# A list scheduler's preferences, replaced by one number per row of work and kind of stage

**Profile.** One profiled execution on the slowest core, in us unless ns is written; L12 is line 12 of the kernel. 1 busy time (PEld: TensorE's weight loads), 2 busy tenths in 40 slices (PEclk: granted clock), 3 DMA queues, 4 the chain that ended last, 5 costly groups with the idle time before them and its releaser, 6 DMA issues.

```text
span 527.1 us, 8648 instructions; the slowest of 8 cores (519.7 to 527.1 us)
## 1 busy us (share of the span) xinstructions
PE 447.8 (85%) x2041; PEld 352.9 (67%) x2041; DVE 352.9 (67%) x881; ACT 354.6 (67%) x692; POOL 188.0 (36%) x186
## 2 busy tenths in 40 slices
PE   3648999477799996987898999999849999979896
PEld 3436778366688884766777767788636788748674
DVE  2787867844686786655545777866576876686773
ACT  2455888655868785776525588777735888856874
POOL 3254464411133343155101051544452344443242
PEclk9976999968989998996779899999969999999999
DMA  8940000000000005300000050000000000000000
GB/s 232 330 149 2 1 2 1 1 0 1 2 1 1 1 1 208 112 1 1 2 0 1 5 157 2 0 2 1 1 0 2 1 2 2 0 0 2 2 21 20
DMA packets 2785, 16.72 MB, mean 32 GB/s; under 512 B 305, under 2 KB 305, under 8 KB 1074
## 3 DMA queue, kind: packets, MB, share of 16 engines
q1 hardware_dynamic: 2738, 16.18, 9.6%
HBM read 15.65 MB, written 0.52 MB: 31 GB/s over the span
## 4 chain that ended last, share of the span: by engine, by line
PE 66%; DVE 12%; issue 9%; ACT 8%; POOL 2%; DMA 1%; DVEq 0%; POOLq 0%; ACTq 0%; SPq 0%
PE group_psum L888 7%; PE group_psum L1036 6%; PE group_psum L889 6%; PE group_psum L890 6%; PE group_psum L1038 6%; PE group_psum L1037 6%; PE group_psum L1273 4%; PE group_psum L917 3%; PE group_psum L1293 2%; DVE group_work L961 2%; PE group_psum L1279 2%; PE group_psum L531 2%; PE group_psum L1861 1%; PE group_psum L683 1%; PE group_psum L1266 1%
## 5 line engine op out<-in xcount | busy, mean ns | idle before, releaser
L994 POOL TENSOR_TENSOR group_hid_low<-group_work,group_hid_high 128x512 fp32r<-128x512 f32 x88 | 117.9, 1341 | 186.1 <-ACT group_hid_high L977 186.0
L961 DVE TENSOR_TENSOR group_work<-group_work,group_psum 128x512 f32<-128x512 f32 x176 | 117.0, 684 | 43.5 <-PE group_psum L917 22.4
L943 ACT ACTIVATE group_work<-group_psum,constants 128x512 f32<-128x512 f32 x176 | 119.2, 686 | 37.2 <-PE group_psum L1038 21.7
L977 ACT ACTIVATE group_hid_high<-group_work 128x512 fp32r<-128x512 f32 x176 | 108.1, 627 | 30.0 <-DVE group_work L961 29.2
L994 DVE TENSOR_TENSOR group_hid_low<-group_work,group_hid_high 128x512 fp32r<-128x512 f32 x88 | 65.5, 747 | 19.4 <-ACT group_hid_high L977 19.2
L888 PE MATMUL group_psum<-tokens_high,big_high 128*128 128x512 f32 x128 | 54.4, 425 | 2.3 <-ACT group_work L943 2.2
L1036 PE MATMUL group_psum<-group_hid_high,big_high 128*128 128x512 f32 x128 | 52.6, 411 | 3.7 <-DVE group_hid_low L994 3.0
L889 PE MATMUL group_psum<-tokens_low,big_high 128*128 128x512 f32 x128 | 52.7, 412 | 0.0
L890 PE MATMUL group_psum<-tokens_high,big_low 128*128 128x512 f32 x128 | 52.3, 409 | 0.0
L1038 PE MATMUL group_psum<-group_hid_high,big_low 128*128 128x512 f32 x128 | 50.8, 397 | 0.0
L1037 PE MATMUL group_psum<-group_hid_low,big_high 128*128 128x512 f32 x128 | 50.6, 395 | 0.0
(11 more groups left out here) (279 smaller groups left out, 901.5 us busy)
## 6 DMA issues: line engine op xcount, KB each, us to landing
big_raw<-in_experts SPq DMA_DIRECT2D x8, 1024.0 KB, 12.0
mid_raw<-in_lstm SPq DMA_DIRECT2D x2, 1024.0 KB, 23.0
mid_raw<-in_experts SPq DMA_DIRECT2D x2, 1024.0 KB, 8.2
small_raw<-in_experts SPq DMA_DIRECT2D x1, 1024.0 KB, 26.1
constants<-in_constants SPq DMA_DIRECT2D x1, 972.5 KB, 7.7
x_all<-in_x SPq DMA_DIRECT2D x2, 256.0 KB, 11.5
out<-x_all SPq DMA_DIRECT2D x2, 256.0 KB, 2.0
constants<-in_constants SPq DMA_DIRECT2D x1, 487.5 KB, 4.6
```

Of the source, the lines that this page charges most:

```text
L943: act.activation(mix.hidden(k), mix.side.up[k % mix.UPS][:, :], mix.layer.act, bias=self.chip.const(f"b1_{mix.layer.n}")[:, k:k + 1]).then ...
L961: dve.tensor_tensor(mix.hidden(k), mix.hidden(k), mix.side.spread[:, :], ALU.mult).then_inc(mix.scaled_ready, 1)
L977: act.activation(mix.halves(k)[0], mix.hidden(k), ACT.Copy).then_inc(mix.high_ready, 1)
L994: return engine.tensor_tensor(low, mix.hidden(k), high.bitcast(F32), ALU.subtract)
```

**Starting point.**

| | before |
|---|---|
| device time, median of 3 | 532.5 us (531.22 to 533.25) |
| profiled execution, its own time | 528.85 us |
| span in the trace, slowest core | 527.1 us (cores 519.7 to 527.1) |
| TensorE (PE) busy | 447.8 us, 85% |
| VectorE (DVE) busy | 352.9 us, 67% |
| ScalarE (ACT) busy | 354.6 us, 67% |
| GpSimd (POOL) busy | 188.0 us, 36% |
| chain that ended last | PE 66%, DVE 12%, issue 9%, ACT 8%, POOL 2%, DMA 1% |
| granted TensorE clock, mean of each core | 0.913 to 0.932 |

**Task.**

```python
x = x + _L0_gnn_ref(_layernorm(x), adj, ...)   # masked attention, softmax over 128 nodes
x = x + _L0_ffn_ref(_layernorm(x), ...)        # 8 experts, hidden 512, relu, top 2
x = x + _L1_gnn_ref(_layernorm(x), adj, ...)   # two graph convolutions, then LSTMs over windows of 1 to 4
x = x + _L1_ffn_ref(_layernorm(x), ...)        # 8 experts, hidden 128, gelu, top 2
x = x + _L2_gnn_ref(_layernorm(x), ..., adj, src, dst)  # attention over 256 edges, segment softmax
x = x + _L2_ffn_ref(_layernorm(x), ...)        # 16 experts, hidden 256, relu, top 2, layer norm
x = x + _L3_gnn_ref(_layernorm(x), ..., adj, ...)       # three hop matrices
x = x + _L3_ffn_ref(_layernorm(x), ...)        # 8 experts, hidden 256, gelu, top 2

# each mixture, with combine (tokens x experts) zero but for the top two:
for e in range(E):
    h = act(x @ W1[e] + b1[e])
    out = out + combine[:, e:e + 1] * (h @ W2[e] + b2[e])
```

**Change tried.** No operation, buffer, semaphore or transfer is changed. `YIELD`, the preference added to the modelled start, had one number per layer and side for chains and for mixtures, plus one per kind of stage. It now has one number for every pair of row and kind of stage. A lower number places the stage earlier. `DELAY`, the modelled time before which a row doesn't begin (or which it waits after the stage that it follows), and `GAP`, the modelled distance between ticks of a split, get values per row as well. The costs of the stages in the scheduler's own clock stay. The rule in `merged` is the same but for where the numbers come from.

```diff
--- before.py
+++ after.py
@@ -1923,19 +1923,43 @@
 
 
 
-YIELD = {"chains": [[0.15, 0.5], [-0.1, 0.0], [-0.25, -0.45], [-0.35, -0.3]],
-         "mixtures": [[0.25, -0.2], [-0.1, 0.0], [0.1, -0.3], [0.0, 0.25]],
-         "tables": 0.95, "biases": 1.35, "splits": [1.45, 1.45, 1.0, -0.05], "stages": {"Up": 0.0, "Down": 0.1, "Spread": -0.1, "Hid": 0.0, "Scale": 0.0, "High": 0.0, "Low": -0.1, "Norm": -0.6, "Routing": 0.0, "Attention": -0.1, "Lstm": 0.0, "Edges": 0.2, "Hops": -0.7, "Convolutions": 0.45, "Tail": -0.1, "AddHidden": 0.25}}
-DELAY = {"layer_one": 17.0, "tables": 0, "split2": 5.0, "split3": 64.0, "second": 24.0}
+YIELD = {"biases.OutputBiases": 2.014, "chain00.Attention": -0.115, "chain00.Norm": -1.769,
+         "chain00.Routing": -0.035, "chain01.Attention": 0.541, "chain01.Norm": -0.244, "chain01.Routing": 0.534,
+         "chain10.AddHidden": -0.16, "chain10.Convolutions": 0.074, "chain10.Lstm": -0.377, "chain10.Norm": -0.754,
+         "chain10.Routing": -0.211, "chain11.AddHidden": 0.303, "chain11.Convolutions": 0.509,
+         "chain11.Lstm": -0.156, "chain11.Norm": -1.078, "chain11.Routing": -0.49, "chain20.Edges": -0.247,
+         "chain20.Norm": 0.008, "chain20.Routing": -0.149, "chain21.Edges": -0.148, "chain21.Norm": -1.134,
+         "chain21.Routing": -1.191, "chain30.Hops": -1.611, "chain30.Norm": -1.229, "chain30.Routing": -0.436,
+         "chain31.Hops": -0.913, "chain31.Norm": -0.772, "chain31.Routing": -0.163, "hop_parts.HopParts": -1.093,
+         "layer_one.LayerOneTables": 0.883, "mix00.Down": 0.531, "mix00.Hid": 0.201, "mix00.High": 0.127,
+         "mix00.Low": -6.258, "mix00.Scale": -0.402, "mix00.Spread": 0.223, "mix00.Tail": 0.327, "mix00.Up": 0.369,
+         "mix01.Down": -0.058, "mix01.Hid": -0.098, "mix01.High": -0.232, "mix01.Low": -0.316,
+         "mix01.Scale": -0.175, "mix01.Spread": -0.379, "mix01.Tail": -0.257, "mix01.Up": -0.102,
+         "mix10.Down": -0.166, "mix10.Hid": -0.55, "mix10.High": -0.521, "mix10.Low": 0.395, "mix10.Scale": 0.352,
+         "mix10.Spread": -2.05, "mix10.Tail": -0.04, "mix10.Up": -0.456, "mix11.Down": -0.188, "mix11.Hid": 0.187,
+         "mix11.High": -0.767, "mix11.Low": -0.178, "mix11.Scale": -2.6, "mix11.Spread": -0.462,
+         "mix11.Tail": -0.802, "mix11.Up": -0.389, "mix20.Down": 0.403, "mix20.Hid": 0.021, "mix20.High": -0.439,
+         "mix20.Low": -0.064, "mix20.Scale": 0.219, "mix20.Spread": 0.024, "mix20.Tail": -0.128, "mix20.Up": 0.174,
+         "mix21.Down": -0.064, "mix21.Hid": 0.326, "mix21.High": -0.115, "mix21.Low": -0.216,
+         "mix21.Scale": -0.312, "mix21.Spread": -0.391, "mix21.Tail": 0.009, "mix21.Up": -0.186,
+         "mix30.Down": 0.666, "mix30.Hid": 0.41, "mix30.High": 0.284, "mix30.Low": -5.406, "mix30.Scale": 0.332,
+         "mix30.Spread": 0.075, "mix30.Tail": 1.198, "mix30.Up": 0.457, "mix31.Down": 0.388, "mix31.Hid": 0.448,
+         "mix31.High": 0.362, "mix31.Low": 1.18, "mix31.Scale": 1.083, "mix31.Spread": -1.121, "mix31.Tail": 6.363,
+         "mix31.Up": 0.383, "setup.Setup": -1.399, "split0.Split": 1.452, "split1.Split": 1.699,
+         "split2.Split": 1.207, "split3.Split": 0.473, "tables.EdgeTables": 0.517}
+DELAY = {"chain00": 1.71, "chain01": 20.25, "chain11": 1.34, "chain20": 1.26, "chain30": 6.45, "mix01": 0.44,
+         "mix10": 42.96, "mix11": 73.44, "mix21": 163.15, "mix30": 100.98, "mix31": 27.66, "layer_one": 21.18,
+         "split0": 3.36, "biases": 0.1, "split1": 42.06, "hop_parts": 97.26, "split2": 0.04, "split3": 53.12}
+GAP = {"split0": 0.8, "split1": 2.41, "split2": 1.89}
 
 
 class Row:
 
 
-    def __init__(self, stages, after=None, delay=0.0, gap=0.0, yields=0.0):
-        self.ticks, self.delay, self.gap, self.yields = ticks_of(*stages), delay, gap, yields
+    def __init__(self, name, stages, after=None):
+        self.name, self.ticks, self.delay, self.gap = name, ticks_of(*stages), DELAY.get(name, 0.0), GAP.get(name, 0.0)
         self.after = [after] if isinstance(after, tuple) else list(after or ())
-        self.at, self.clock = 0, 0.0 if after else delay
+        self.at, self.clock = 0, 0.0 if after else self.delay
 
 
 def merged(rows):
@@ -1957,7 +1981,7 @@
             if all(tick in ended for tick in needs):
                 ready = max([row.clock] + [ended[tick] + (row.delay if row.at == 0 and tick in row.after else 0.0) for tick in needs])
                 start = min([max(ready, free[engine]) for engine, _ in stage.costs(t) if engine.isupper()], default=ready)
-                rank = start + row.yields + YIELD["stages"].get(type(stage).__name__, 0.0)
+                rank = start + YIELD.get(f"{row.name}.{type(stage).__name__}", 0.0)
                 if best is None or rank < best[0]:
                     best = rank, start, ready, row
         if best is None:
@@ -2018,21 +2042,20 @@
                 mixture = Mixture(chip, routings[-1], splits[layer.n], mixtures[-GROUPS] if layer.n else None)
                 mixtures.append(mixture)
                 before[g] = [mixture.done]
-                chains.append(Row([norm, *stages, routing_norm, routings[-1]], ends[g],
-                                  DELAY["second"] if layer.n == 0 and g else 0.0, yields=YIELD["chains"][layer.n][g]))
-                parts += [Row([part], yields=YIELD["mixtures"][layer.n][g]) for part in [mixture.tail] + mixture.parts]
+                chains.append(Row(f"chain{layer.n}{g}", [norm, *stages, routing_norm, routings[-1]], ends[g]))
+                parts += [Row(f"mix{layer.n}{g}", [part]) for part in [mixture.tail] + mixture.parts]
                 ends[g] = mixture.tail, mixture.tail.ticks - 1
 
         first, second = mixtures[0], mixtures[1]
         order = merged(chains + parts + [
-            Row([setup], delay=3.0), Row([layer_one], delay=DELAY["layer_one"], yields=YIELD["biases"]),
-            Row([tables], (setup, 0), DELAY["tables"], yields=YIELD["tables"]),
-            Row([splits[0]], delay=10.0, gap=0.8, yields=YIELD["splits"][0]),
-            Row(biases, delay=9.0, yields=YIELD["biases"]),
-            Row([lstm_split, splits[1]], (first.up, 0), gap=1.5, yields=YIELD["splits"][1]),
-            Row([hop_parts], (tables, tables.ticks - 1)),
-            Row([splits[2]], [(mixture.down, mixture.K - 1) for mixture in (first, second)], DELAY["split2"], gap=1.5, yields=YIELD["splits"][2]),
-            Row([splits[3]], [(lstm, lstm.ticks - 1) for lstm in lstms], DELAY["split3"], gap=1.5, yields=YIELD["splits"][3])])
+            Row("setup", [setup]), Row("layer_one", [layer_one]),
+            Row("tables", [tables], (setup, 0)),
+            Row("split0", [splits[0]]),
+            Row("biases", biases),
+            Row("split1", [lstm_split, splits[1]], (first.up, 0)),
+            Row("hop_parts", [hop_parts], (tables, tables.ticks - 1)),
+            Row("split2", [splits[2]], [(mixture.down, mixture.K - 1) for mixture in (first, second)]),
+            Row("split3", [splits[3]], [(lstm, lstm.ticks - 1) for lstm in lstms])])
         with nc.Block() as block:
             @block.sync
             def _(sp):
```

**Estimate beforehand.** The prediction took TensorE to bound the kernel, busy for 447.8 of 527.0 us. Its terms summed as 532.5 - 4 - 7 - 1 + 3 = 523.5 us, in a range of 510 to 539 us.

**After the run.** Change in run time: -3.3%.

| | before | after |
|---|---|---|
| device time, median of 4 | 532.35 us (531.22 to 533.25) | 515.21 us (511.38 to 517.92) |
| ratio, with its 95% interval | | 0.967 (0.961 to 0.974) |
| profiled execution, its own time | 528.85 us | 515.18 us |
| span, slowest core | 527.1 us | 513.6 us |
| median span of the cores of either die | 526.0, 524.1 us | 511.2, 510.2 us |

A forecast was written before the change was run, and what follows sets the result against it.

The forecast's parts named there:

- the small holes: TensorE's idle time behind the first 60 us, about 55 us in all: an eighth of it, 7 us, counted as gain.
- That TensorE bounds: Whole kernel: TensorE busy 447.8 of 527.0 us; work stays, only its 79 us without work and lower-clock time can move.
- 4 us at the start: Before the first routing, side 0 waits 5.9 us alone; side 1's first chain begins sooner, 4 us gained.
- 1 us from the clock: TensorE's granted clock, 0.75 between 240 and 300 us, costs up to 15 us there; 1 us of gain counted.
- 3 us lost by the strong preference for Low: First and last layers (-6.3 and -5.4): a VectorE operation right behind a cast it must await, 3 us lost.
- The strongest other way: VectorE, held in order behind such Lows, starves TensorE; another 60 us stretch falls to clock 0.75, 15 us more, so 540 us.

**Why the prediction was right, and where its terms were not.**

The forecast was faster, 523.5 us in a range of 510 to 539; the kernel takes 515.2 us, 17.1 us less than 532.35. The mechanism was right (the work stays, TensorE's idle time shrinks), and the size was half of what came: 9 us forecast. That the time fell inside the range owes more to the width of 29 us than to the four terms, of which only that of the small holes was a large part of the gain.

**The main cause.** Two sides share TensorE, and each engine runs its instructions in a fixed order. The change places the handovers anew: where one side's mixture ends and the other's begins, the next mixture's first units stand ahead of the last units of the one that ends (side 1's layer 2 mixture begins behind 29 of side 0's 32 Downs, before behind all 32; side 0's layer 3 mixture behind 22 of side 1's 32, before behind 29), and, in layer 1, the ending side's last unit and Tail stand ahead of the rest of the other side's chain. TensorE's idle time fell from 79.2 to 64.3 us, with its busy time at 447.8 and 448.7 us; the largest single hole that went, at the handover from side 0's layer 2 mixture to side 1's, had 7.8 us idle before and 2.9 us after. The two halves of the order each gain, and the gains add up: with the new order from side 0's layer 2 mixture on alone the kernel took 523.3 us (8.6 us less), with it until there alone 521.7 us (10.2 us less).

**A handover's gain was kept only where the next one was placed for it.** This was not in the prediction, and it bears on the size. With the old order put back between side 0's layer 1 and layer 2 mixtures, so that the last layer 1 unit and Tail stand behind side 1's convolutions and the start of its first LSTM, the kernel took 522.7 us, 7.5 us more: three quarters of the first half's 10.2 us. The medians of the cores show the last unit's Down 8.0 us later, and side 0's next mixture 7.8 us later. The new order from side 0's layer 2 mixture until its layer 3 mixture took 533.7 us, no gain, though the first handover in it gained as in the new order; with the next handover new as well, 526.3 us. And with the new numbers of side 1's layer 1 mixture alone, which end it 3 us sooner, the kernel took 536.2 us, 0.8% more. So this part of the numbers doesn't pay alone, and a sum over them one by one would have missed it.

**Point by point.**

- That TensorE bounds, and that only its idle time and its clock can move: right.
- 4 us at the start, from the 5.9 us wait ahead of the first routing and an earlier second side: failed. That wait shrank to 3.2 us, but side 0's norm of layer 1 begins at 101.6 us after and 100.7 us before. The idle time of the first 60 us fell by 2.6 us, but by then the lead was gone: the start gave nothing that lasted.
- 7 us of the 55 us of small holes, an eighth: right in kind, mis-sized. That idle time fell from 55.4 to 43.1 us, 12.3 us. These holes weren't small and even: 4.9 us of it was one handover (7.8 us idle between 376 and 405 us before, 2.9 us between 373 and 403 us after). Counting an eighth of a sum, in place of going through the handovers, was the step that failed.
- 1 us from the clock: the clock did rise, but what that gave isn't shown. The stretch from 240 to 300 us rose from 0.75 to 0.86, and the dies' median granted clocks from 0.916 and 0.922 to 0.936 and 0.938. But TensorE's busy time didn't fall (445.0 and 445.3 us, medians over the cores). A low clock and holes stood together in some stretches (0.82 with 7.8 us idle in 29 us, at the handover before), but not in all: the first 30 us before had 15.1 us idle at 1.00. What the clock gave isn't seen apart from the holes.
- 3 us lost by the strong preference for Low: failed. TensorE's waits for a Low of VectorE or GpSimd were 4.1 us before (3.0 and 1.1) and 4.9 us after (2.7 and 2.2), less than a microsecond more. The step ahead of it was right: side 0's Lows of the first and last layers do stand directly behind their casts in the new order, where before most stood three or four ticks behind. But VectorE didn't lose by it: its waits for these casts, over all layers, fell from 19.2 to 16.8 us.
- The strongest other way, VectorE held up and another stretch at 0.75: didn't come. Its like exists: with the order new from side 0's layer 2 mixture on and changed back inside side 1's, the kernel took 546.3 us, with a clock of 0.74 from 400 to 440 us. Side 0's norm, hops and routing of layer 3, with none of side 1's units between, did it, not a Low.

**What stays open.** That the lost lead in the layer 1 stretch begins at side 0's last Down is read from the trace; no run moves that Down and the Tail alone. The microsecond at the end, where the two layer 3 mixtures run side by side, was not separated either. Only the cut at the start of side 0's layer 2 mixture stands where both orders have placed exactly the same work; at the others a part of what was lost can be the cut's own hole. Why a higher mean clock left TensorE's busy time where it was stays open. And the size isn't sharp: the interval of the ratio leaves 14 to 21 us, and the profiled pair differs by 13.7 us (528.85 and 515.18).

**What to carry to other kernels.**

When two independent streams share in-order engines, look at each handover and ask what of the next stream stands ahead of the last units of the one that ends; count the engine's idle time there, not a share of the whole. Test an order by splicing two orders at a tick, and cut where both have placed the same work, since a cut inside a handover can make a hole of its own (15.5 us in 40 us here). Don't count a gain at one handover as kept: in these runs it was gone by the next one unless that was moved too (533.7 against 526.3 us).

**What the runs showed of the hardware that was not expected.**

That a chain run alone costs twice. When the order was changed back so that side 0's norm, hops and routing of layer 3 ran with nothing of side 1 between, TensorE was busy for 24.5 us from 400 to 440 us, at a mean granted clock of 0.74; with side 1's units in between it was 39.2 us, at 1.00, the upper level of 2.4 GHz. So here the units of the other side filled the holes and the clock was at its upper level as well. Idle time alone doesn't bring the clock down in every stretch, though: the first 30 us of the kernel before had 15.1 us of it at 1.00.

What the lower level costs shows where side 0's last layer 1 unit had been placed late: a 128x512 matmul of the LSTM took 0.63 us at 230.3 us, behind waits of 1.7 and 1.6 us, with a granted clock of 0.50 from 230 to 231 us, that is 1.2 GHz; a Down's of the same shape took 0.39 us at 233.5 us, with a clock of 1.00 from 233 to 234 us.
